# Graph layer on one core: the shared slot's matmul over 128 partitions, all four PSUM copies on ScalarE

## The chip, the cores and the metric

The kernel runs on one core of a Trainium2 chip. The metric is the device time of one execution in microseconds (us). A core has TensorE (matmuls, PE; its weight loads are PEld), VectorE (DVE), ScalarE (ACT), GpSimd (POOL) and SyncE (SP), which run side by side and meet at semaphores, and 16 DMA engines.

## What is computed

A graph layer with normalization in front, over N = 100000 nodes of D = 96 features and E = 150000 edges sorted by target. 100000 of the edges are self loops; the other 50000 are called far here.

```python
h = jnp.maximum(_layernorm(x, axis=-1), 0.0)
messages = h[src] @ W + b
out = jax.ops.segment_sum(messages, dst, num_segments=num_nodes)
deg = jnp.clip(segment_sum(ones, dst), 1.0, None)
x = x + out / deg[:, None]
```

## The kernel before

**Preparation** (the first 80 us or so). The 50000 far edges are packed into a list, and from it a table of source rows and one of targets is made, for every group of nodes (`src_table`, `tgt_table`). The function `gnn_layer` holds all of it; VectorE, GpSimd and TensorE take part.

**The loop.** Nodes go in windows of 384 (`WINDOW`, three tiles of 128 rows), windows in pairs (a bank of each pair is even or odd), and four windows are one step (`GROUP = 4`); there are 66 steps (`STEPS`), whose buffers turn in a ring of three (`RING`). The first three and the last three steps are written out, those between run in a hardware loop. The far edges of one pair of windows fill up to 448 places: three slots of 128 rows of its own, and one half, 64 partitions, of a slot that both pairs share. So a step has seven slots (`GS`): 0 to 2 for the first pair, 3 to 5 for the second, and slot 6 (`SHARED`), whose partitions 0 to 63 belong to the first pair and 64 to 127 to the second.

What a step does, engine by engine:

- SyncE loads x (`x_in`) and stores the results (`y`), two halves each.
- GpSimd gathers the source rows of the seven slots into `x_far` with one indirect DMA per slot (L507), up to two steps ahead; before it starts a step's gathers it waits for `h_ready`, three steps back.
- VectorE takes the statistics of the own rows (L566) and the gathered rows (L749), makes the hit matrices (`hits`, `compare`, L769: 1 where a column's node is the row's target), computes scale and shift of the normalization (L788, L794), copies window 1's sums out of PSUM (`copy_zT`, L803), and finishes: the reciprocal of the degree (L814) and y = sums * reciprocal + x (L824). All of it is for the next step except the copy and the finish. The order is written out in `body` of the vector block: targets, statistics, degrees of the step before (second half), hits of window 0, finish of the step before, `copy_zT`, hits of window 1, inverse, shift with the hits of window 2, degrees (first half), hits of window 3, finish (first half).
- ScalarE normalizes: `h` = Relu(scale * x + shift), twelve instructions for own rows (L987) and seven for gathered ones (L981), then copies the sums of windows 0, 2 and 3 out of PSUM (L961). In each window w it normalizes that window's rows and then copies window w - 1. One square root (L965) stands in window 2.
- TensorE sums per window (`sums`): three transposes of h into a PSUM bank (L1057), and onto them the far rows by hit matrices. Even windows have two such matmuls (L1063, 360 columns; L1064, 216), odd windows three: L1069, 264 columns; L1071, 384; and L1072 for the shared slot, 150 columns, which reads 64 partitions of h and hit3 only. Then comes `product` of the window before, six matmuls in the trace (L1082), which needs the copy zT. Every f32 matmul is two passes, each with its own weight load, so the trace has it twice.

The compare of hit3 (in `early_hits`, a == 0) is made once per step, in the hits of window 1, for both pairs together: partitions of the first half hold the first pair's hits, those of the second half the second pair's. `node3` holds the node numbers that it compares with. Semaphores that matter below: `z_ready` (sums done), `zT_copied` (VectorE's copy done), `zT_ready` (ScalarE's copies done), `hits_ready`, `h_ready`, `gathered` and `c_pool` (constants made by GpSimd).

Of the kernel before, what the change touches and what calls it, by code (L numbers as in the profile page):

```python
# [24 lines left out]
P = 128  # L25
# [15 lines left out]
TILES = 3  # L41
WINDOW = TILES * P
# [12 lines left out]
FAR_SLOTS = ((0, 1), (2, SHARED), (3, 4), (5,))  # L55
DVE_COPY = 1
RING = 3
TABLE_ROWS = 66
TESTS = 6


# [5 lines left out]
def gnn_layer(nc, x, src, dst, W, b, out):  # L67
# [27 lines left out]
    with ExitStack() as ctx:  # L95
# [13 lines left out]
        node2 = sb("node2", [P, TILES, P])  # L109
        node3 = sb("node3", [P, TILES, P - SKIP3])  # L110
        Waug = sb("Waug", [A, A])
# [17 lines left out]
        hit2 = sb("hit2", [P, RING, PAIRS_STEP, TILES, P])  # L129
        hit3 = sb("hit3", [P, RING, TILES, P - SKIP3])  # L130
        zT = sb("zT", [A, GROUP, WINDOW])
# [14 lines left out]
        zT_ready = sem("zT_ready")  # L146
        zT_copied = sem("zT_copied")
        m_ready = sem("m_ready")
# [238 lines left out]
        def _(pool):  # L387
            C = 0

            def link(ins):  # L390
# [46 lines left out]
                      allow_small_or_imprecise_dtypes=True).then_inc(c_pool, 1)  # L437
            pool.iota(node3[:, :, :], [[1, TILES], [TILES, P - SKIP3]], base=WINDOW + TILES * SKIP3,
                      channel_multiplier=0, allow_small_or_imprecise_dtypes=True).then_inc(c_pool, 1)
            link(pool.memset(later[:, :], 1.0))  # L440
# [94 lines left out]
        def _(dve):  # L535
# [205 lines left out]
            broken = edges_broken(dve)  # L741
            dve.wait_ge(c_pool, 10)

# [27 lines left out]
            def early_hits(r, w):  # L771
                a, bank = divmod(w, 2)
                if bank == 0:
                    compare(hit0[:, r, a], node0[:, :, :], r, FULL * a)
                elif a == 0:
                    compare(hit3[:, r], node3[:, :, :], r, SHARED)

# [12 lines left out]
            def shift(it, r):  # L790
# [4 lines left out]
                                         op0=ALU.mult, op1=ALU.mult).then_inc(ln_ready, 1)  # L795

            def copy_zT(it, r, first):
                s = it * RING + r
                dve.wait_ge(z_ready, s * GROUP + DVE_COPY + 1)
                if not first:  # L800

                    dve.wait_ge(m_ready, (s - 1) * GROUP + DVE_COPY + 1)
                dve.tensor_copy(zT[:, DVE_COPY, :], ps[0:A, DVE_COPY, 0:WINDOW]).then_inc(zT_copied, 1)  # L803

# [35 lines left out]
            def body(it, first, last):  # L840

                for r in range(RING):
                    before = (it, r - 1) if r > 0 else (it - 1, RING - 1)
                    after = (it, r + 1) if r < RING - 1 else (it + 1, 0)
                    old = r > 0 or not first
                    new = r < RING - 1 or not last
                    if new:
                        targets(*after)
                        own_statistics(*after)
                        far_statistics(*after).then_inc(stats_ready, 1)  # L850
                    if old:
                        degrees(*before, 1)
                    if new:
                        hits(*after, 0)
                    if old:
                        finish(*before, 1)
                    copy_zT(it, r, first and r == 0)
                    if new:
                        hits(*after, 1)
                    if new:  # L860
                        inverse(*after)
                        early_hits(after[1], 2)
                        shift(*after)
                        late_hits(after[1], 2)
                    degrees(it, r, 0)
                    if new:
                        early_hits(after[1], 3)
                    if new:
                        late_hits(after[1], 3)
                    finish(it, r, 0)  # L870
# [58 lines left out]
        def _(act):  # L929
# [24 lines left out]
            def copy_zT(s, w, first):  # L954
                if w == DVE_COPY:
                    return
                act.wait_ge(z_ready, s * GROUP + w + 1)
                if not first:

                    act.wait_ge(m_ready, (s - 1) * GROUP + w + 1)  # L960
                act.activation(zT[:, w, :], ps[0:A, w, 0:WINDOW], ACT.Copy).then_inc(zT_ready, 1)  # L961
# [44 lines left out]
        def _(pe):  # L1006
# [13 lines left out]
            pe.wait_ge(w_loaded, 32)  # L1020
            pe.wait_ge(c_pool, 12)
            for g in range(BLOCKS):
# [19 lines left out]
            def zT_taken(s, w):  # L1042

                if w == DVE_COPY:
                    pe.wait_ge(zT_copied, s + 1)
                else:
                    pe.wait_ge(zT_ready, s * (GROUP - 1) + w + (w < DVE_COPY))

            def sums(s, r, w, first):
# [17 lines left out]
                else:  # L1067
                    mine = slice(a * HALF, (a + 1) * HALF)
                    pe.matmul(Z[:, :, 0:END1], h[:, r, k + 1, :],  # L1069
                              hit1[:, r, a, MID0:].rearrange("p (t n) -> p t n", t=TILES), start=False, stop=False)  # L1070
                    pe.matmul(Z[:, :, :], h[:, r, k + 2, :], hit2[:, r, a], start=False, stop=False)  # L1071
                    pe.matmul(Z[:, :, SKIP3:], h[mine, r, GT + SHARED, :], hit3[mine, r],  # L1072
                              start=False, stop=True).then_inc(z_ready, 1)
# [60 lines left out]
```

## Time and profile before

| | us |
|---|---|
| median of 3 runs | 709.03 (708.98 to 709.59) |
| profiled execution | 708.48 |
| its span, first to last instruction | 706.6 |
| TensorE busy | 620.7 |
| VectorE busy | 647.3 |
| ScalarE busy | 564.3 |
| GpSimd busy | 505.9 |
| mean granted TensorE clock | 0.943 |

A page of the profile gives each engine's busy time and share of the span, the chain of work that ended last, followed back from the last instruction, and the costliest groups of instructions by line, with the idle time in front of them and what ended it ("issue" where nothing that the profile shows did). A timeline gives start and length of instructions, those of one line that follow each other merged into one row with their count. Instructions of one engine overlap in part: the start of the next one after a row tells what it cost, its length tells when its result was there. Profile lines such as L1072 are lines of the kernel before.

### The profile page before, as it was taken

The page shows a single profiled execution, that of the slowest core. Times are in us where ns is not written, and L with a number is a line of the kernel's source. Part 1 is how long each engine was busy: PE and PEld are TensorE (multiplying, and loading weights), DVE is VectorE, ACT ScalarE, POOL GpSimd, SP SyncE. Part 2 cuts the span into 40 slices and gives each one's busy share as a digit, 9 for nine tenths or more (in the row PEclk, how much of TensorE's full clock was granted, in tenths as well). Part 3 has the DMA queues.
Part 4 walks back from the last instruction along what each step waited for, and adds up shares of the span by engine and source line. Part 5 has one row for each costly group of instructions (what it writes and reads, how often), then busy time and mean ns, then how long its engine had stood idle before and what let it go on. Part 6 is the DMA issues. An engine that isn't in the chain of part 4 may idle for free.

```text
span 706.6 us, 15443 instructions
## 1 busy us (share of the span) xinstructions
PE 620.7 (88%) x3744; PEld 465.4 (66%) x3744; DVE 647.3 (92%) x2642; ACT 564.3 (80%) x1534; POOL 505.9 (72%) x517
## 2 busy tenths in 40 slices
PE   2000099999999999999999999999999999999997
PEld 2000077777777777777777777777777777777775
DVE  6993779999999999999999999999999999999994
ACT  3000189999999999999999999999999999999985
POOL 6184677777777777777777777777777777777740
PEclk9555589999999999999999999999999999999999
DMA  7013135665555655556555556555555555555551
GB/s 238 5 29 92 31 81 166 173 170 169 151 164 169 173 167 156 162 165 172 170 169 157 155 167 173 166 153 163 167 172 170 167 156 162 164 172 167 155 143 69
DMA packets 89068, 105.41 MB, mean 149 GB/s; under 512 B 13046, under 2 KB 80630, under 8 KB 89050
## 3 DMA queue, kind: packets, MB, share of 16 engines
q1 hardware_dynamic: 72630, 79.11, 36.9%
q0 software_dynamic: 16000, 24.90, 15.3%
q10 hardware_dynamic: 420, 1.21, 0.5%
q8 instruction: 5, 0.08, 0.1%
q14 instruction: 13, 0.11, 0.0%
HBM read 64.35 MB, written 40.81 MB: 149 GB/s over the span
## 4 chain that ended last, share of the span: by engine, by line
PE 87%; DVE 7%; DMA 2%; POOL 1%; issue 1%; ACT 0%; SPq 0%; DVEq 0%; POOLq 0%
PE ps L1082 28%; PE ps L1057 12%; PE ps L1071 12%; PE ps L1063 11%; PE ps L1069 8%; PE ps L1072 8%; PE ps L1064 7%; DVE key L620 2%; DVE found L615 2%; POOL x_far L507 1%; DMA e_src<-in_src_dram 1%; DMA wpairs<-packed,start_i 1%; DMA packed<-pairs,rank_i 0%; DMA x_far<-in_x_dram,src_table 0%; DVE hit L769 0%
## 5 line engine op out<-in xcount | busy, mean ns | idle before, releaser
L507 POOL DMA_INDIRECT x_far<-in_x_dram,src_table x462 | 468.0, 1013 | 147.2 <-issue 140.5
L987 ACT ACTIVATE h<-x_in,ln 128x96 f32<-128x96 f32 x792 | 310.0, 458 | 0.0
L1082 PE MATMUL ps<-Waug,zT 97*128 97x97 f32 x1584 | 226.5, 279 | 0.0
L1082 PEld LDWEIGHTS ps<-Waug,zT 97*128 97x128 f32 x1584 | 206.6, 191 | 26.3 <-issue 23.9
L981 ACT ACTIVATE h<-x_far,ln 128x96 f32<-128x96 f32 x462 | 192.0, 458 | 2.5 <-DVE ln L794 2.5
L824 DVE SCALAR_TENSOR_TENSOR y<-ps,recip,x_in 128x96 f32<-128x96 f32 x792 | 189.4, 307 | 0.2
L769 DVE TENSOR_SCALAR hit<-node,far_n 128x360 f32<-128x360 f32 (+3 forms) x462 | 179.2, 412 | 0.1
L961 ACT ACTIVATE zT<-ps 97x384 f32<-97x384 f32 x198 | 95.9, 484 | 60.0 <-PE ps L1064 46.4
L1057 PE MATMUL ps<-ident,h 128*97 128x128 f32 x792 | 131.1, 274 | 9.7 <-ACT h L987 9.7
L566 DVE BATCH_NORM_STATS2 stats<-x_in 128x6 f32<-128x192 f32 x396 | 110.4, 348 | 0.0
L1071 PE MATMUL ps<-hit,h 128*97 128x384 f32 x264 | 106.7, 486 | 0.0
L1057 PEld LDWEIGHTS ps<-ident,h 128*97 128x97 f32 x792 | 96.0, 165 | 10.0 <-ACT h L987 9.9
L1063 PE MATMUL ps<-hit,h 128*97 128x360 f32 x264 | 102.1, 469 | 0.0
L1072 PEld LDWEIGHTS ps<-hit,h 64*97 64x97 f32 x264 | 32.0, 158 | 75.4 <-issue 75.4
L1069 PE MATMUL ps<-hit,h 128*97 128x264 f32 x264 | 80.8, 388 | 0.0
L749 DVE BATCH_NORM_STATS2 stats<-x_far 128x6 f32<-128x192 f32 x264 | 75.1, 348 | 6.0 <-DMA x_far<-in_x_dram,src_table 5.7
L1064 PE MATMUL ps<-hit,h 128*97 128x216 f32 x264 | 70.2, 348 | 0.0
L1064 PEld LDWEIGHTS ps<-hit,h 128*97 128x97 f32 x264 | 43.5, 165 | 36.9 <-issue 0.6
L1072 PE MATMUL ps<-hit,h 64*97 64x150 f32 x264 | 65.1, 327 | 0.0
L1071 PEld LDWEIGHTS ps<-hit,h 128*97 128x97 f32 x264 | 43.4, 164 | 15.6 <-issue 0.3
L814 DVE RECIPROCAL recip<-ps 128x6 f32<-128x6 f32 x132 | 25.7, 195 | 28.4 <-PE ps L1082 24.3
L1028 PE MATMUL ps<-ident,wedge 66*128 66x66 f32 x12 | 2.2, 323 | 55.3 <-DVEq L691 55.3
(123 smaller groups left out, 306.8 us busy)
## 6 DMA issues: line engine op xcount, KB each, us to landing
x_in<-in_x_dram SPq DMA_DIRECT2D x132, 288.0 KB
out_dram<-y SPq DMA_DIRECT2D x132, 288.0 KB, 3.3
x_far<-in_x_dram,src_table POOLq DMA_INDIRECT x462
packed<-zeros ACTq DMA_DIRECT2D x3, 394.7 KB
e_dst<-in_dst_dram SPq DMA_DIRECT2D x1, 525.0 KB, 4.7
e_src<-in_src_dram SPq DMA_DIRECT2D x1, 525.0 KB, 5.6
packed<-pairs,rank_i POOLq DMA_INDIRECT x12, 3.2
wpairs<-packed,start_i POOLq DMA_INDIRECT x6, 4.5
```

Of the source, the lines that this page charges most:

```text
L507: pool.indirect_dma_start(out=x_far[:, r, t, :], out_offset=None, in_=x, in_offset=bass.IndirectOffsetOnAxis(ap=src_table[:, s, t:t + 1], ...
L769: return dve.tensor_scalar(out, nodes, far_n[:, r, slot:slot + 1], None, ALU.is_equal)
L824: last = dve.scalar_tensor_tensor(out=y[:, r, w0 + w, t * D:t * D + D], in0=M[:, w, t, 0:D], scalar=recip[:, half, w, t:t + 1], in1=x_in[: ...
L981: act.activation(h[:, r, k, 0:D], x_far[:, r, slot, :], ACT.Relu, bias=L[:, 2, k:k + 1], scale=L[:, 1, k:k + 1])
L987: done = act.activation(h[:, r, k, 0:D], x_in[:, r, w, t * D:t * D + D], ACT.Relu, bias=L[:, 2, k:k + 1], scale=L[:, 1, k:k + 1])
L1057: pe.matmul(ps[0:A, w, t * P:(t + 1) * P], h[:, r, w * TILES + t, :], ident[:, :], start=(t == 0), stop=False, is_transpose=True)
L1063: pe.matmul(Z[:, :, 0:END0], h[:, r, k, :], hit0[:, r, a], start=False, stop=False)
L1064: pe.matmul(Z[:, :, SKIP1:], h[:, r, k + 1, :], hit1[:, r, a, 0:MID0].rearrange("p (t n) -> p t n", t=TILES), start=False, stop=True).then ...
L1069: pe.matmul(Z[:, :, 0:END1], h[:, r, k + 1, :], hit1[:, r, a, MID0:].rearrange("p (t n) -> p t n", t=TILES), start=False, stop=False)
L1071: pe.matmul(Z[:, :, :], h[:, r, k + 2, :], hit2[:, r, a], start=False, stop=False)
L1072: pe.matmul(Z[:, :, SKIP3:], h[mine, r, GT + SHARED, :], hit3[mine, r], start=False, stop=True).then_inc(z_ready, 1)
L1082: last = pe.matmul(ps[:, 4 + w, t * A:(t + 1) * A], zT[:, w, t * P:(t + 1) * P], Waug[:, :], start=True, stop=True)
```

## The change

The hit matrix of the shared slot gets a copy for each pair. `node3` becomes [128, 2, 3, 50]; in its copy a, the partitions of the other half are set to 0.5 (`NOWHERE`), which no target equals, so that the compare, now over 300 columns, gives zeros there. L1072 then reads all 128 partitions of the slot in both pairs: the rows of the other pair meet zeros. VectorE's `copy_zT` and its semaphore go; ScalarE copies window 1 as it does the others, after it has normalized window 2's rows. GpSimd makes one constant more before the loop, and VectorE two memsets and a wait.

```diff
-DVE_COPY = 1
+NOWHERE = 0.5
-        node3 = sb("node3", [P, TILES, P - SKIP3])
+        node3 = sb("node3", [P, PAIRS_STEP, TILES, P - SKIP3])
-        hit3 = sb("hit3", [P, RING, TILES, P - SKIP3])
+        hit3 = sb("hit3", [P, RING, PAIRS_STEP, TILES, P - SKIP3])
...
-            pool.iota(node3[:, :, :], [[1, TILES], [TILES, P - SKIP3]], base=WINDOW + TILES * SKIP3,
-                      channel_multiplier=0, allow_small_or_imprecise_dtypes=True).then_inc(c_pool, 1)
+            for a in range(PAIRS_STEP):
+                pool.iota(node3[:, a], [[1, TILES], [TILES, P - SKIP3]], base=WINDOW + TILES * SKIP3,
+                          channel_multiplier=0, allow_small_or_imprecise_dtypes=True).then_inc(c_pool, 1)
...
-            dve.wait_ge(c_pool, 10)
+            dve.wait_ge(c_pool, 11)
+            for a in range(PAIRS_STEP):
+                link(dve.memset(node3[(1 - a) * HALF:(2 - a) * HALF, a], NOWHERE))
+            settle()
...
-                    compare(hit3[:, r], node3[:, :, :], r, SHARED)
+                    compare(hit3[:, r], node3[:, :, :, :], r, SHARED)
...
-            def copy_zT(it, r, first):
-                s = it * RING + r
-                dve.wait_ge(z_ready, s * GROUP + DVE_COPY + 1)
-                if not first:
-
-                    dve.wait_ge(m_ready, (s - 1) * GROUP + DVE_COPY + 1)
-                dve.tensor_copy(zT[:, DVE_COPY, :], ps[0:A, DVE_COPY, 0:WINDOW]).then_inc(zT_copied, 1)
...
-                    copy_zT(it, r, first and r == 0)
...
-                if w == DVE_COPY:
-                    return
...
-                if w == DVE_COPY:
-                    pe.wait_ge(zT_copied, s + 1)
-                else:
-                    pe.wait_ge(zT_ready, s * (GROUP - 1) + w + (w < DVE_COPY))
+                pe.wait_ge(zT_ready, s * GROUP + w + 1)
...
-                    mine = slice(a * HALF, (a + 1) * HALF)
...
-                    pe.matmul(Z[:, :, SKIP3:], h[mine, r, GT + SHARED, :], hit3[mine, r],
+                    pe.matmul(Z[:, :, SKIP3:], h[:, r, GT + SHARED, :], hit3[:, r, a],
```

## Rows read from the trace of the kernel before

**Rows 1.** The page: the span, and busy time by engine.
```profile
span 706.6 us, 15443 instructions
...
PE 620.7 (88%) x3744; PEld 465.4 (66%) x3744; DVE 647.3 (92%) x2642; ACT 564.3 (80%) x1534; POOL 505.9 (72%) x517
```

**Rows 2.** The page: the chain that ended last, shares of the span by engine.
```profile
PE 87%; DVE 7%; DMA 2%; POOL 1%; issue 1%; ACT 0%; SPq 0%; DVEq 0%; POOLq 0%
```

**Rows 3.** Busy us (instructions) in ten steps; last: granted clock, DMA share, GB/s.
```profile
200.00:292.53 92.53, 92.53 (x561) 69.24 (x560) 89.11 (x351) 83.95 (x231) 71.16 (x71) 1.00 0.59 165
```

**Rows 4.** TensorE's timeline, half a step: start us, length us, what, count.
```profile
405.24 0.49 PE L1057 MATMUL ps<-ident,h 128*97 128x128 f32 x3
405.56 0.77 PE L1063 MATMUL ps<-hit,h 128*97 128x360 f32 x2
406.17 0.53 PE L1064 MATMUL ps<-hit,h 128*97 128x216 f32 x2
406.54 0.81 PE L1082 MATMUL ps<-Waug,zT 97*128 97x97 f32 x6
407.18 0.49 PE L1057 MATMUL ps<-ident,h 128*97 128x128 f32 x3
...
407.95 0.81 PE L1071 MATMUL ps<-hit,h 128*97 128x384 f32 x2
408.69 0.49 PE L1072 MATMUL ps<-hit,h 64*97 64x150 f32 x2
409.12 0.91 PE L1082 MATMUL ps<-Waug,zT 97*128 97x97 f32 x6
409.86 0.49 PE L1057 MATMUL ps<-ident,h 128*97 128x128 f32 x3
```

**Rows 5.** The page's groups: busy us, mean ns, idle before and its releaser.
```profile
L1072 PEld LDWEIGHTS ps<-hit,h 64*97 64x97 f32 x264 | 32.0, 158 | 75.4 <-issue 75.4
```

**Rows 6.** ScalarE's timeline around two of its copies.
```profile
406.77 0.47 ACT L961 ACTIVATE zT<-ps 97x384 f32<-97x384 f32 x1
407.14 0.81 ACT L981 ACTIVATE h<-x_far,ln 128x96 f32<-128x96 f32 x2
...
411.36 0.49 ACT L961 ACTIVATE zT<-ps 97x384 f32<-97x384 f32 x1 [0.68 <-PE ps L1064]
```

**Rows 7.** VectorE's timeline: the copy and the compares behind it.
```profile
409.61 0.54 DVE L803 COPY zT<-ps 97x384 f32<-97x384 f32 x1
410.07 0.61 DVE L769 TENSOR_SCALAR hit<-node,far_n 128x150 f32<-128x150 f32 x2
410.61 0.26 DVE L788 RECIPROCAL ln<-ln 128x19 f32<-128x19 f32 x1
...
411.10 0.64 DVE L769 TENSOR_SCALAR hit<-node,far_n 128x480 f32<-128x480 f32 x1
```

**Rows 8.** GpSimd's timeline: gathers in four places.
```profile
123.20 1.50 POOL L507 DMA_INDIRECT x_far<-in_x_dram,src_table  x1 [0.30 <-issue]
...
296.54 1.12 POOL L507 DMA_INDIRECT x_far<-in_x_dram,src_table  x1 [0.30 <-issue]
...
299.22 1.18 POOL L507 DMA_INDIRECT x_far<-in_x_dram,src_table  x1 [0.30 <-issue]
...
408.82 0.94 POOL L507 DMA_INDIRECT x_far<-in_x_dram,src_table  x1 [0.30 <-issue]
410.07 1.43 POOL L507 DMA_INDIRECT x_far<-in_x_dram,src_table  x1 [0.30 <-issue]
```

**Rows 9.** Step 0's last gather, and the first far statistics of steps 0, 1, 65.
```profile
80.82 0.94 POOL L507 DMA_INDIRECT x_far<-in_x_dram,src_table  x1 [0.30 <-issue]
...
83.22 1.15 DVE L749 BATCH_NORM_STATS2 stats<-x_far 128x6 f32<-128x192 f32 x4 [2.06 <-DMA x_far<-in_x_dram,src_table]
...
92.02 1.15 DVE L749 BATCH_NORM_STATS2 stats<-x_far 128x6 f32<-128x192 f32 x4 [3.19 <-DMA x_far<-in_x_dram,src_table]
...
683.77 0.88 DVE L749 BATCH_NORM_STATS2 stats<-x_far 128x6 f32<-128x192 f32 x3
```

More of the change, by code:

```diff
@@ L146, in gnn_layer @@
         zT_ready = sem("zT_ready")
-        zT_copied = sem("zT_copied")
         m_ready = sem("m_ready")
@@ L1020, in _ @@
             pe.wait_ge(w_loaded, 32)
-            pe.wait_ge(c_pool, 12)
+            pe.wait_ge(c_pool, 13)
             for g in range(BLOCKS):
```

## The prediction

> **What bounds the kernel now.** First the page's busy shares and the chain that ended last: VectorE is busy 92%, TensorE 88%, ScalarE 80% [rows 1], but the chain runs through TensorE for 87% of the span [rows 2]. Next the busy times over ten loop steps (from 92.02 to 683.77 are 64 steps [rows 9], 9.25 us each, of four windows): TensorE 92.53 of 92.53, VectorE 89.11, ScalarE 83.95, and the granted clock is 1.00 [rows 3]. So VectorE has 0.34 us free per step, ScalarE 0.86, TensorE none. Its timeline shows what fills it [rows 4]. Two even-window sums take 0.61 us (360 columns) and 0.37 (216); the slope is 0.24/(2*144) = 0.83 ns a column and pass. At that slope the two passes of 384 columns take 0.65 us, and those of 150 columns 0.26. The trace has 0.74 (407.95 to 408.69) and 0.43 (408.69 to 409.12), and the six product matmuls behind them take 0.74 where the six of the other window take 0.64. These are the two passes of the shared slot's matmul L1072, with its neighbours: 0.09 + 0.17 + 0.10 = 0.36 us are lost around it, every second window. Its weight loads are the only ones with a large idle time in front that no semaphore ended, 75.4 us in 132 windows [rows 5]. What sets this line apart is that it has 64 rows (`mine`); all others have 97 or 128, and going from 128 rows to 97 (L1064 to L1082) costs nothing in rows 4.
>
> **TensorE after the change.** L1072 reads 128 rows. Taken at the slope, the odd window loses 0.36 us, and the step goes from 9.25 to 9.25 - 2*0.36 = 8.53. Weights of 97 columns in front of a 150-column pass don't bind: three 128-column transposes, each with its own 97-column weights, start 0.11 us apart [rows 4], under the 0.13 of such a pass. Bounds: nothing gained if the stall hangs on something else of that line, 0.36 if on its rows; I take 0.36, since only rows differ and all three gaps adjoin the same matmul. Alone this would be 66*0.72 = 48 us.
>
> **VectorE.** It loses the copy L803: 409.61 to 410.07, 0.46 us from its start to the next one's [rows 7]. The compare into hit3 doubles from 150 to 300 columns. It stands in a pair of compares of 150 and 384 columns that takes 0.54 us (410.07 to 410.61), so 150 columns more cost 0.15 at that rate, fixed costs included; nothing at the least. Sum: 8.91 - 0.46 + 0.15 = 8.60, bounds 8.45 and 8.60. The two memsets of node3 and the wait behind them stand before the first gathered rows are read; there VectorE sits idle 2.06 us for the gather at 83.22 [rows 9], so they cost nothing, and 0.5 us at most if that cover were gone. The second iota on GpSimd (a few tenths) lies in the first 12 us, ahead of GpSimd waits that are longer: nothing.
>
> **ScalarE.** It gains one copy L961 per step: 0.37 us to the next start (406.77 to 407.14), 0.49 alone [rows 6]. Busy 8.40 per step becomes 8.77 to 8.89. Of the 8.40 some is the tail of an instruction in front of a wait (0.68 us of idle sits before one copy [rows 6]), which overlaps when nothing is waited for: 19 normalizations at 0.36, four copies at 0.37 and one square root at 0.2 make 8.5. So ScalarE's own floor is between 8.5 and 8.9. What stands behind the added wait (z_ready of window 1) are window 3's four normalizations, for which TensorE's sums wait; between those two sums TensorE has products, sums and products, about 2.6 us, against 0.5 + 4*0.36 + 0.1 = 2.0 on ScalarE. It is hidden, with 0.6 us to spare.
>
> **GpSimd, which is what comes next.** It issues seven gathers per step, each 1.25 us after the last (408.82 to 410.07): 7*1.25 = 8.75 us, more than the 8.53 of TensorE and the 8.60 of VectorE. Now there is room: in each step one gather takes 1.43 us, not 0.94 [rows 8], while VectorE runs the row of SBUF-to-SBUF compares from 410.07 to 411.74 [rows 7]. It ends at 411.50, 0.40 after the 480-column compare started, and so it does in step after step, so GpSimd is held by these compares and keeps VectorE's pace; where it meets them elsewhere it loses 0.24 (1.18 us at 299.22), less, or nothing. After the change GpSimd can't be ahead any more: VectorE waits for the last gather to land, as in the start of the loop, where the last issue ends at 81.76 and the statistics start at 83.22, 1.46 later, and the next ones 8.80 after that [rows 9]. This fixes where compares and gathers meet. With the copy gone the row of compares begins 3.5 us after the statistics; the gathers start 0.10, 1.35, 2.60 and 3.85 us after them. The third is early enough, the fourth starts about 0.35 us into the compares, where the stalls of rows 8's second kind were met. I take 0.15 a step, bounds 0 and 0.56 (1.50 - 0.94, the longest of the loop but for its first [rows 8]): 8.90 us.
>
> The Trainium skill names this (SBUF — State Buffer, section SBUF: two separate sides): a VectorE instruction in a two-port mode takes the port pair that it shares with GpSimd for its whole length, and descriptors of GpSimd-issued DMAs wait for it. The 1.43 us beside the compares agrees with that; by the rule a longer hit3 compare speaks against this change, and if every meeting cost the whole stall, the sum would end at no gain.
>
> **The sum.** First statistics at 83.22; the last at 683.77 [rows 9], 65 steps; then 22.8 us to the end of the 706.6 span [rows 1]. In that tail TensorE still passes two to five stalls of 0.36; I take 1.5 us off. Span = 83.2 + 65*8.90 + 21.3 = 683.0. The profiled execution took 708.48, 1.9 more than its span: 684.9, say 685. The median of the runs, 709.03, is 0.5 above the profiled one, less than a measurement can tell.
>
> **Rivals.** (a) ScalarE becomes the bound: it carries what VectorE gave up. For it: 8.40 + 0.37 to 0.49 is above TensorE's 8.53. Against: part of it is tails. A step of 8.80 to 8.89 gives 83.2 + 65*8.85 + 21.3 + 1.9 = 682, between 678 and 684. The Trainium skill advises to use both ScalarE and VectorE for emptying PSUM (TensorEngine Tiling, section PSUM Bottleneck), which is this rival.
> (b) The gathers keep the full stall, since compares and gathers again meet at the worst point: 8.75 + 0.50 to 0.56 = 9.25 to 9.31, so 708 to 712, no change to a little slower. The chain would have moved from TensorE to GpSimd. For it: the stall was 0.49 or more in most steps before. Against: then GpSimd was free to run ahead into it; now landing times set the meeting.
> (c) Slower: the same, and a second meeting at the two compares 1.3 us after the statistics, where a gather starts at 1.35; the longest one that the trace has there is 1.12 us, 0.18 over [rows 8]. A step of 8.75 + 0.56 + 0.18 = 9.49 gives 83.2 + 65*9.49 + 22.8 + 1.9 = 725. It decides once the stalls sum to more than 9.25 - 8.75 = 0.50 us a step, about 0.02 more with the tail's credit.
> (d) The gap around L1072 has another cause than its rows: TensorE stays at 9.25, the copy moved is worth nothing, 709.
>
> **How the numbers follow.** Gathers set a step of 8.75 to 9.17: 0.58. (a): 0.24. (b): 0.08. (c): 0.05. (d): 0.05. The likeliest gives 685. The low end, 674, is GpSimd without any stall, 83.2 + 65*8.75 + 21.3 + 1.9 = 675, and one more for the rounding of 1.25. The high end, 702, is a step of 9.17, a stall of 0.42. That leaves out (b), (c), (d) and little else. A measurement of this kernel can tell about 0.2% (1.4 us) from no change; with (b) split over the line, faster 0.85, same 0.08, slower 0.07.
>
> **What would show it.** TensorE: from L1071 to L1072 0.65 us, L1072 0.26, no idle "issue" time before the loads of L1072. If L1072 still has it, (d). GpSimd at 1.25 us without pauses and VectorE's far statistics (L749) waiting for the DMA into x_far: the forecast; its long gathers counted give the stall. ScalarE with no idle time and TensorE waiting for h or zT: (a). A TensorE busy share that falls while the span falls too is expected in both; a clock that falls to the lower level with it would make the forecast wrong upwards.

## The result, and the profile after

| | before | after |
|---|---|---|
| median, us | 709.02 (6 runs) | 697.38 (695.91 to 701.21, 6 runs) |
| ratio | 1 | 0.9836, 95% interval 0.9807 to 0.9865 |
| profiled execution, its span | 708.48, 706.6 | 698.92, 697.1 |

The change makes the kernel 1.6% faster. The forecast was 685 with 674 to 702: the time lies in the range, but the gain is 11.6 us where 24 were forecast. The mean granted clock is 0.943 in both. In the changed kernel the lines move: L1057 is now L1046, L1063 L1052, L1064 L1053, L1069 L1057, L1071 L1059, L1072 L1060 and L1082 L1070; L749 is L752, L769 L772, L814 L809, L824 L819; L961 is L953, L981 and L987 are L973 and L979. The gathers are L507 in both.

The page after: busy times, the chain by engine, and six groups (busy us, mean ns, idle before and who ended it). They answer to [rows 1, 2, 5] and, for L953, to the page's group of ScalarE's copies.

```profile
PE 586.1 (84%) x3744; PEld 482.0 (69%) x3744; DVE 607.3 (87%) x2578; ACT 583.6 (84%) x1600; POOL 498.6 (72%) x518
...
POOL 32%; PE 23%; issue 13%; ACT 11%; DMA 10%; DVE 9%; POOLq 0%; SPq 0%; DVEq 0%; ACTq 0%
...
L507 POOL DMA_INDIRECT x_far<-in_x_dram,src_table x462 | 460.9, 998 | 147.3 <-issue 134.2
...
L953 ACT ACTIVATE zT<-ps 97x384 f32<-97x384 f32 x264 | 126.4, 479 | 3.7 <-PE ps L1060 2.3
L1046 PEld LDWEIGHTS ps<-ident,h 128*97 128x97 f32 x792 | 95.2, 164 | 41.6 <-ACT h L979 25.8
L752 DVE BATCH_NORM_STATS2 stats<-x_far 128x6 f32<-128x192 f32 x264 | 75.5, 348 | 42.5 <-DMA x_far<-in_x_dram,src_table 41.7
L1060 PEld LDWEIGHTS ps<-hit,h 128*97 128x97 f32 x264 | 43.5, 165 | 42.2 <-issue 42.2
L1053 PEld LDWEIGHTS ps<-hit,h 128*97 128x97 f32 x264 | 43.5, 165 | 36.9 <-issue 0.6
```

The chain has left TensorE (87% before, 23% now) for GpSimd's gathers and their transfers. VectorE waits 41.7 us in all for gathered rows, and TensorE's transposes wait behind ScalarE, which waits behind VectorE. How full the gathers are can be read from the mean of L507: seven of them, each with 0.305 us behind it (the mean over the loop), are 7*(0.998 + 0.305) = 9.12 us a step. The statistics of step 3 and of step 65 are 62*9.11 us apart; before it was 9.25. So GpSimd makes no further pause. The weight loads of L1060 still have 42.2 us of idle "issue" time in front of them, not none as the prediction's sign against rival (d) wanted. Before it was 75.4 [rows 5]. L1053, at the same place in the even windows, has 36.9 in both kernels, so what is left isn't peculiar to this line; the matmuls' starts settle the question.

TensorE's timeline over one odd window in the changed kernel answers to [rows 4].

```profile
371.12 0.49 PE L1046 MATMUL ps<-ident,h 128*97 128x128 f32 x3
371.45 0.61 PE L1057 MATMUL ps<-hit,h 128*97 128x264 f32 x2
371.89 0.81 PE L1059 MATMUL ps<-hit,h 128*97 128x384 f32 x2
372.54 0.42 PE L1060 MATMUL ps<-hit,h 128*97 128x150 f32 x2
372.79 0.81 PE L1070 MATMUL ps<-Waug,zT 97*128 97x97 f32 x6
373.44 0.49 PE L1046 MATMUL ps<-ident,h 128*97 128x128 f32 x3
```

From L1059 to L1060 it takes 0.65 us (0.74 before), L1060 0.25 (0.43), the products 0.65 (0.74 before, behind L1072). That is the 0.36 us of the working. What bounds the kernel stands in two other timelines. First GpSimd's and VectorE's around steps 30 and 31.

```profile
353.52 0.95 POOL L507 DMA_INDIRECT x_far<-in_x_dram,src_table  x1 [0.30 <-issue]
354.78 0.95 POOL L507 DMA_INDIRECT x_far<-in_x_dram,src_table  x1 [0.30 <-issue]
356.03 0.95 POOL L507 DMA_INDIRECT x_far<-in_x_dram,src_table  x1 [0.30 <-issue]
357.28 1.06 POOL L507 DMA_INDIRECT x_far<-in_x_dram,src_table  x1 [0.30 <-issue]
358.65 1.34 POOL L507 DMA_INDIRECT x_far<-in_x_dram,src_table  x1 [0.30 <-issue]
...
362.80 0.95 POOL L507 DMA_INDIRECT x_far<-in_x_dram,src_table  x1 [0.30 <-issue]
...
356.00 1.15 DVE L752 BATCH_NORM_STATS2 stats<-x_far 128x6 f32<-128x192 f32 x4
357.07 0.18 DVE L809 RECIPROCAL recip<-ps 128x6 f32<-128x6 f32 x1
357.16 0.75 DVE L772 TENSOR_SCALAR hit<-node,far_n 128x360 f32<-128x360 f32 x2
...
359.18 0.70 DVE L772 TENSOR_SCALAR hit<-node,far_n 128x300 f32<-128x300 f32 x2
...
360.28 0.46 DVE L772 TENSOR_SCALAR hit<-node,far_n 128x480 f32<-128x480 f32 x1
...
366.40 0.36 DVE L752 BATCH_NORM_STATS2 stats<-x_far 128x6 f32<-128x192 f32 x1 [1.81 <-DMA x_far<-in_x_dram,src_table]
```

Two gathers are held, 0.12 and 0.40 us: one that started 0.1 us after a pair of compares did (357.16), one 0.5 us before the row of compares (359.18 on). And the last gather of step 31 ends at 363.75, but VectorE's statistics start at 366.40, 2.65 us later; those of step 30, whose last gather ended at 354.47 (353.52 + 0.95), started at 356.00, 1.53 later. SyncE's timeline tells these two apart.

```profile
354.49 0.38 SPq L329 DMA_DIRECT2D x_in<-in_x_dram  x1
...
363.10 0.39 SPq L329 DMA_DIRECT2D x_in<-in_x_dram  x1
363.69 0.39 SPq L333 DMA_DIRECT2D out_dram<-y  x1
```

At 363.10 the load of half a step's x is issued before the last gather has been (363.75), at 354.49 just behind it. It is so through the whole loop: each of the 20 waits of more than 1 us (steps 4 to 65) follows a load issued 0.17 to 0.74 us before the last gather's end, and in front of the 15 shorter ones it came later, at 0.15 us before that end or behind it. So it looks as if VectorE, where it is early with its finish, pushes back with its own release of the load the gather that it needs next, and then waits 1.8 us. held_after, below, tests this.

### The profile page after: what moved, and what is told of

Same layout as the page of the kernel before. It is cut to its first block, busy times and chain, and to the rows that moved or that the text cites. A ratio compares the mean times of both kernels' runs of the same rounds, so it can differ in the third digit from the quotient of the medians.

```text
span 697.1 us, 15306 instructions
## 1 busy us (share of the span) xinstructions
PE 586.1 (84%) x3744; PEld 482.0 (69%) x3744; DVE 607.3 (87%) x2578; ACT 583.6 (84%) x1600; POOL 498.6 (72%) x518
## 4 chain that ended last, share of the span: by engine, by line
POOL 32%; PE 23%; issue 13%; ACT 11%; DMA 10%; DVE 9%; POOLq 0%; SPq 0%; DVEq 0%; ACTq 0%
POOL x_far L507 32%; DMA x_far<-in_x_dram,src_table 8%; ACT h L979 7%; PE ps L1070 7%; PE ps L1046 4%; PE ps L1059 3%; PE ps L1052 3%; DVE key L620 2%; ACT h L973 2%; PE ps L1057 2%; DVE found L615 2%; PE ps L1053 2%; DVE stats L752 2%; PE ps L1060 1%; ACT zT L953 1%
## 5 line engine op out<-in xcount | busy, mean ns | idle before, releaser
L507 POOL DMA_INDIRECT x_far<-in_x_dram,src_table x462 | 460.9, 998 | 147.3 <-issue 134.2
L979 ACT ACTIVATE h<-x_in,ln 128x96 f32<-128x96 f32 x792 | 309.8, 457 | 0.0
L1070 PE MATMUL ps<-Waug,zT 97*128 97x97 f32 x1584 | 213.0, 270 | 0.0
L1070 PEld LDWEIGHTS ps<-Waug,zT 97*128 97x128 f32 x1584 | 209.5, 192 | 2.5
L973 ACT ACTIVATE h<-x_far,ln 128x96 f32<-128x96 f32 x462 | 192.0, 458 | 2.5 <-DVE ln L797 2.5
L819 DVE SCALAR_TENSOR_TENSOR y<-ps,recip,x_in 128x96 f32<-128x96 f32 x792 | 189.1, 306 | 0.2
L772 DVE TENSOR_SCALAR hit<-node,far_n 128x360 f32<-128x360 f32 (+3 forms) x462 | 175.3, 404 | 0.0
L1046 PE MATMUL ps<-ident,h 128*97 128x128 f32 x792 | 137.3, 282 | 35.6 <-ACT h L979 35.6
L953 ACT ACTIVATE zT<-ps 97x384 f32<-97x384 f32 x264 | 126.4, 479 | 3.7 <-PE ps L1060 2.3
L1046 PEld LDWEIGHTS ps<-ident,h 128*97 128x97 f32 x792 | 95.2, 164 | 41.6 <-ACT h L979 25.8
L752 DVE BATCH_NORM_STATS2 stats<-x_far 128x6 f32<-128x192 f32 x264 | 75.5, 348 | 42.5 <-DMA x_far<-in_x_dram,src_table 41.7
L1059 PE MATMUL ps<-hit,h 128*97 128x384 f32 x264 | 107.4, 489 | 0.0
L1052 PE MATMUL ps<-hit,h 128*97 128x360 f32 x264 | 102.1, 469 | 0.0
L1057 PE MATMUL ps<-hit,h 128*97 128x264 f32 x264 | 80.8, 388 | 0.0
L1060 PEld LDWEIGHTS ps<-hit,h 128*97 128x97 f32 x264 | 43.5, 165 | 42.2 <-issue 42.2
L1053 PE MATMUL ps<-hit,h 128*97 128x216 f32 x264 | 70.2, 348 | 0.0
L1053 PEld LDWEIGHTS ps<-hit,h 128*97 128x97 f32 x264 | 43.5, 165 | 36.9 <-issue 0.6
L1060 PE MATMUL ps<-hit,h 128*97 128x150 f32 x264 | 55.3, 291 | 0.0
L1059 PEld LDWEIGHTS ps<-hit,h 128*97 128x97 f32 x264 | 43.5, 165 | 15.6 <-issue 0.3
L957 ACT ACTIVATE ln<-stats,eps 128x19 f32<-128x19 f32 x66 | 20.8, 315 | 30.0 <-DVE stats L752 29.8
```

The costliest lines, as they stand in the source:

```text
L507: pool.indirect_dma_start(out=x_far[:, r, t, :], out_offset=None, in_=x, in_offset=bass.IndirectOffsetOnAxis(ap=src_table[:, s, t:t + 1], ...
L772: return dve.tensor_scalar(out, nodes, far_n[:, r, slot:slot + 1], None, ALU.is_equal)
L819: last = dve.scalar_tensor_tensor(out=y[:, r, w0 + w, t * D:t * D + D], in0=M[:, w, t, 0:D], scalar=recip[:, half, w, t:t + 1], in1=x_in[: ...
L973: act.activation(h[:, r, k, 0:D], x_far[:, r, slot, :], ACT.Relu, bias=L[:, 2, k:k + 1], scale=L[:, 1, k:k + 1])
L979: done = act.activation(h[:, r, k, 0:D], x_in[:, r, w, t * D:t * D + D], ACT.Relu, bias=L[:, 2, k:k + 1], scale=L[:, 1, k:k + 1])
L1046: pe.matmul(ps[0:A, w, t * P:(t + 1) * P], h[:, r, w * TILES + t, :], ident[:, :], start=(t == 0), stop=False, is_transpose=True)
```

## The experiments

Stalls below are (mean of L507 - 0.944)*7 in us per step, which leaves in the slow first gather (1.76 us); 0.944 is what a gather takes that nothing holds. The step is the time from the statistics of step 3 to those of step 65 over 62. Ratios are to the kernel before, run beside each kernel, with 95% intervals; kernels whose intervals overlap can't be told apart. The kernel before has a step of 9.25 us, an L507 mean of 1013 ns and stalls of 0.48. In all kernels with seven gathers but copy_only the step is 8.74 us, 7*(0.944 + 0.305), plus the stalls, to 0.05 us: there GpSimd issues all but without a pause.

| kernel | median us | ratio | step us | L507 mean ns | stalls |
|---|---|---|---|---|---|
| after | 697.38 | 0.9836 (0.9807, 0.9865) | 9.11 | 998 | 0.38 |
| copy_only | 709.41 | 1.0 (0.9985, 1.0015) | 9.25 | 984 | 0.28 |
| rows_only | 687.51 | 0.9688 (0.9664, 0.9712) | 8.94 | 974 | 0.21 |
| padded | 689.03 | 0.9709 (0.9693, 0.9725) | 8.94 | 975 | 0.22 |
| six_gathers | 670.42 | 0.945 (0.9421, 0.948) | 8.64 | 1015 | (six a step) |
| rows_six | 672.32 | 0.9466 (0.9442, 0.949) | 8.65 | 988 | (six a step) |
| tiny_compares | 676.04 | 0.953 (0.95, 0.9559) | 8.71 | 947 | 0.02 |
| short_stores | 695.17 | 0.9806 (0.9789, 0.9822) | 9.05 | 989 | 0.32 |
| held_after | 704.57 | 0.9924 (0.991, 0.9939) | 9.24 | 1013 | 0.48 |
| held_rows | 706.33 | 0.9952 (0.9939, 0.9964) | 9.25 | 1014 | 0.49 |
| spread_after | 694.43 | 0.9784 (0.9768, 0.9801) | 9.03 | 987 | 0.30 |
| spread_rows | 699.3 | 0.9862 (0.9846, 0.9879) | 9.11 | 997 | 0.37 |
| half_spread | 701.09 | 0.9867 (0.9841, 0.9892) | 9.19 | 1003 | 0.41 |
| half_spread_held | 702.4 | 0.9895 (0.9881, 0.991) | 9.21 | 1009 | 0.46 |
| placed | 693.16 | 0.9747 (0.9722, 0.9772) | 9.00 | 981 | 0.26 |
| placed_held | 693.69 | 0.9776 (0.9746, 0.9806) | 8.94 | 972 | 0.20 |
| before_six | 710.7 | 1.0007 (0.9993, 1.0022) | 9.26 | 989 | (six a step) |

### Each half of the change alone: rows_only and copy_only

rows_only is the kernel before with the 128 rows and the doubled hit3, and with VectorE's copy as it was.

```diff
-                    mine = slice(a * HALF, (a + 1) * HALF)
-                    pe.matmul(Z[:, :, SKIP3:], h[mine, r, GT + SHARED, :], hit3[mine, r],
+                    pe.matmul(Z[:, :, SKIP3:], h[:, r, GT + SHARED, :], hit3[:, r, a],
```

> The kernel before with the first half of the change alone: the shared slot's matmul reads 128 partitions, hit3 is made for each half, and VectorE keeps its copy of window 1's sums. Theory (gathers held up by compares): TensorE falls to 8.53 us a step as in the whole change, VectorE needs 8.91 + 0.15 = 9.06, the gathers 8.75 plus about 0.4 of stalls = 9.1 to 9.15; so 697 to 700 us, all or nearly all of the change's gain. Rival (VectorE's copy is the rest of the bound): VectorE never gets below 9.06 and its waits come on top, 9.2 a step, 704 us or more.

copy_only is the kernel after with those lines as before.

> The kernel after with L1072's matmul back on 64 partitions and one hit3 for both halves: only the copy is moved from VectorE to ScalarE. Theory: TensorE keeps its 0.36 us twice a step, 9.25 us a step, 708 to 710 us. Rival (the gain comes from a lighter VectorE): the step falls with VectorE's 8.45, to about 9.1, 698 us.

copy_only does nothing, 709.41, as the theory had it: with the 64-row matmul in place a lighter VectorE is worth nothing. rows_only gave 687.51, which neither theory had: the first half of the change alone gains 21.5 us, and the second half gives 10 of them back. That was the question for the rest.

### The gathers: tiny_compares and six_gathers

tiny_compares makes each compare on one column from step 3 on, so it leaves the hit matrices undone.

```diff
+                if not whole[0]:
+                    one = (slice(None),) + (slice(0, 1),) * (len(nodes.shape) - 1)
+                    out, nodes = out[one], nodes[one]
```

> The kernel after whose compares (L772) work on one column instead of 150 to 480 from step 3 on; instructions, waits and all seven gathers stay. Theory: no gather takes longer than 0.95 us, the step is seven gathers, 8.75 us, 674 to 678 us; the 0.38 us of stalls per step are the difference from the kernel after. Rival (landing times or ScalarE set the step): it stays at 8.9 to 9.1, 685 to 697 us, although no gather is held.

six_gathers leaves out the gather of slot 6 from step 3 on.

```diff
-                for t in range(GS):
+                for t in range(GS if s < RING else SHARED):
```

> The kernel after without the gather of slot 6 from step 3 on (that slot's rows stay those of the first three steps; the rest of the work is all there). Theory: six gathers need 7.5 us plus at most 0.5 of stalls, the next floor shows, which TensorE (8.53), VectorE (8.6) and ScalarE (8.5 to 8.9) share: 8.6 to 8.7 a step, 663 to 671 us. Rival (ScalarE with four copies is the bound already): 8.85 to 8.95, 680 to 687 us. Rival (the late landing of a gather sets the step, not the issue): landings stay late, 690 us or more.

GpSimd's group and the engines' busy times from 200 to 600 us (TensorE, its weight loads, VectorE, ScalarE, GpSimd), first tiny_compares:

```profile
L507 POOL DMA_INDIRECT x_far<-in_x_dram,src_table x462 | 437.4, 947 | 147.7 <-issue 133.5
...
200.00:600.00 400.00, 398.12 (x2575) 329.15 (x2574) 315.55 (x1563) 397.67 (x1104) 302.48 (x321) 1.00 0.66 175
```

The same window of six_gathers:

```profile
200.00:600.00 400.00, 400.00 (x2594) 331.46 (x2593) 377.14 (x1574) 399.91 (x1112) 281.94 (x277) 1.00 0.64 170
```

Without compares no gather is held (947 ns), and the step is 8.71 us. With one gather less TensorE is never idle and ScalarE neither, at 8.64; the chain that ended last runs through TensorE for 84% of the span. Both results are within the times that the gather theory had. So under the gathers lies a floor of 8.64. TensorE's own share of it is 8.52 where nothing is waited for (in this trace 1.93 us for an even window and 2.33 for an odd one, twice); the rest is its transposes' wait for ScalarE's h. The 9.11 of the kernel after are gathers and their stalls. The seven compares of a step cost GpSimd 0.38 us and so the kernel 21 us.

### Did the gathers bind before, and what is the moved copy worth without them: before_six, rows_six

The same edit on the kernel before, and on rows_only.

> The kernel before with six gathers a step instead of seven from step 3 on (slot 6 keeps the rows of the first three steps). Theory: TensorE bound the kernel before, 9.25 us a step, 708 to 710 us, no change. Rival (gathers with their stalls set the pace before as well): 700 us or less.

> The kernel with 128 rows in L1072 and the copy left on VectorE, with six gathers a step. Theory (with gathers out of the way, VectorE at 8.88 us a step is the bound, so there the moved copy is worth its 0.24 us a step against the 8.64 of the kernel after with six gathers): 8.88 a step, 684 to 687 us. Rival (ScalarE's fourth copy costs as much as VectorE's saves): 670 us, as the other.

before_six: 710.7 us, no change. The gathers did not bind the kernel before. rows_six came at 672.32, not at the 684 to 687 that I expected: VectorE's busy time there is 399.95 of 400, but at 8.65 us a step, so VectorE's own work with the copy is 8.65 at most (the chain runs through TensorE for 84%, as in six_gathers), and the 8.88 that I took as its own contained waiting for gathers. The moved copy is worth 1.9 us at most (670.42 against 672.32, two runs each, with steps of 8.64 and 8.65) where gathers don't bind; where they do, it costs 10. ScalarE's fourth copy is not what costs it, since ScalarE carries it in six_gathers too.

### More work on VectorE instead of the copy: padded

The kernel after, with two scalar_tensor_tensors more in the second finish, into a tile that nobody reads. Nothing is left out.

```diff
+                for t in range(2 * half):
+                    dve.scalar_tensor_tensor(
+                        out=pad[:, t], in0=M[:, 0, t, 0:D], scalar=recip[:, half, 0, t:t + 1], ...)
```

> The kernel after, all of its work kept, with two more scalar_tensor_tensors of 96 columns (0.45 us, result thrown away) on VectorE per step, where the kernel before had its copy. ScalarE still makes all four copies. Theory (VectorE's pace decides where compares meet gathers and when the loads and stores are issued; ScalarE's fourth copy is harmless): added work makes it faster, 8.9 to 8.95 us a step as with the copy left on VectorE (8.935), 686 to 690 us. Rival (the fourth copy on ScalarE costs the 10 us between the kernel after and the one with the copy left on VectorE): 697 us or slower.

689.03: 0.45 us of useless work per step makes the kernel 8.4 us faster, to within 1.5 us of rows_only, with ScalarE still making all four copies. So the second half of the change costs what it costs because it takes time out of VectorE, not because it adds it to ScalarE.

VectorE's and GpSimd's timeline of rows_only shows a step as most of them are there (54 of 62 take 8.7 to 8.9 us). Rows as above.

```profile
254.14 1.13 DVE L754 BATCH_NORM_STATS2 stats<-x_far 128x6 f32<-128x192 f32 x4
255.28 0.77 DVE L774 TENSOR_SCALAR hit<-node,far_n 128x360 f32<-128x360 f32 x2
...
257.32 0.54 DVE L808 COPY zT<-ps 97x384 f32<-97x384 f32 x1
257.78 0.78 DVE L774 TENSOR_SCALAR hit<-node,far_n 128x300 f32<-128x300 f32 x2
...
255.81 1.05 POOL L509 DMA_INDIRECT x_far<-in_x_dram,src_table  x1 [0.30 <-issue]
257.16 0.94 POOL L509 DMA_INDIRECT x_far<-in_x_dram,src_table  x1 [0.30 <-issue]
258.41 0.97 POOL L509 DMA_INDIRECT x_far<-in_x_dram,src_table  x1 [0.31 <-issue]
```

The row of compares starts 3.64 us after the statistics (254.14 to 257.78), in the kernel after 3.18 (356.00 to 359.18). Here the gathers start in the middle between rows and lose 0.14 us; there one starts 0.5 us ahead of the row and loses 0.40. Over steps 3 to 65 a gather is held by more than 0.35 us 27 times in the kernel after, twice in rows_only and never in padded, and the stalls alone, 0.38 against 0.21, are 62*0.17 = 10.5 us, the whole difference of the two medians (9.9). In rows_only VectorE waits for a landing only 3 times from 200 to 600 us, in the kernel after 17 times.

### The late landings: short_stores, held_after, held_rows

short_stores writes a third of each row's bytes and leaves the rest of the output out.

> The kernel after whose stores write a third of the rows' bytes (only the first 96 columns of 288 of each partition's window row leave; the rest of the output is not written). Theory: the last gather lands 1.5 us after its issue also where it took 2.6, VectorE's long waits go, but the issue of gathers with its stalls still sets the step: 8.95 to 9.1, 687 to 697 us. Rival (late landings set the step): all of it goes, 8.75 to 8.8, 675 to 679 us.

In held_after and held_rows SyncE waits for the next step's seven gathers before it issues the first half's load and store; nothing is left out.

```diff
                             sp.wait_ge(y_ready, s * 2 - 1 + half)
+                        if half == 0:
+                            sp.wait_ge(gathered[(r + 1) % RING], (it + (r == RING - 1)) * (16 * GS) + 16 * GS)
                         load(s + 2, (r + 2) % RING, half)
```

> The kernel after, in which SyncE waits until all seven gathers of the next step have landed before it issues the first half's load and store. Theory (a load or store issued before the last gather's end pushes that gather's landing from 1.5 to 2.6 us, and the long waits of VectorE come from it): no landing over 1.6 us, VectorE waits 0.3 to 0.4 us in nearly every step instead of 1.8 in every third, 8.95 to 9.05 us a step, 687 to 694 us. Rival (the late landings only reflect VectorE's own delays): landing times stay, 697 us.

> The kernel with the copy left on VectorE and the same wait on SyncE. Theory: its occasional steps of 10.1 us after a late landing go, 8.88 to 8.90 us a step, 683 to 686 us, the best of all. Rival (SyncE's wait delays loads that VectorE then waits for): 688 us or more.

short_stores came at 695.17, 2 us under the kernel after, which the intervals don't tell apart: late landings stayed (15 of 63 statistics still started over 2.4 us after the last gather, 20 of 63 in the kernel after), so smaller stores alone don't take them away. The wait on SyncE does: GpSimd's, SyncE's and VectorE's timeline of held_after.

```profile
310.65 0.94 POOL L509 DMA_INDIRECT x_far<-in_x_dram,src_table  x1 [0.30 <-issue]
...
313.27 0.39 SPq L329 DMA_DIRECT2D x_in<-in_x_dram  x1
...
313.09 1.15 DVE L754 BATCH_NORM_STATS2 stats<-x_far 128x6 f32<-128x192 f32 x4 [0.81 <-DMA x_far<-in_x_dram,src_table]
...
316.27 0.70 DVE L774 TENSOR_SCALAR hit<-node,far_n 128x300 f32<-128x300 f32 x2
...
314.39 1.04 POOL L509 DMA_INDIRECT x_far<-in_x_dram,src_table  x1 [0.30 <-issue]
315.74 1.34 POOL L509 DMA_INDIRECT x_far<-in_x_dram,src_table  x1 [0.31 <-issue]
```

Issued after the landing, the load disturbs nothing: statistics start 1.5 to 1.7 us after the last gather (311.59 to 313.09) in nearly every step. That part of the theory holds. But the time went up, to 704.57 and 706.33, where I expected 687 to 694 and 683 to 686. With every landing on time VectorE sits at the same place behind the gathers, and in held_after that place costs 0.1 to 0.2 and 0.40 us in most steps (0.40 in 52 of 62), which are then 9.3 us long. This is the rival (b) of the prediction, made to happen in each step. In the kernel after the late landings throw VectorE out of that place every third step; removing them made it permanent. Going by these two kernels, the late landings are not what makes the kernel after slow: with them its stalls are 0.38, without them 0.48. VectorE did not wait for x_in in held_after or held_rows, so delayed loads are not the reason.

### Where the compares stand: spread_after, spread_rows, half_spread, half_spread_held, placed, placed_held

The same instructions on VectorE in other orders. In the spread kernels no compare stands next to another, and those of windows 2 and 3 come after the first half's degrees.

> The kernel after with the same instructions on VectorE in another order: every compare stands alone between two finishing instructions out of PSUM, none next to another; scale and shift of the normalization come before window 2's and 3's compares. Theory: a gather is held by at most one compare, 0 to 0.15 us of stalls per step, 8.75 to 8.9 us a step, 675 to 685 us. Rival (the sum of compare time in a step counts, not their row): stalls stay near 0.38 a step, 697 us.

> The same order of compares with the copy of window 1 left on VectorE (behind the finish of the step before). Theory: VectorE's own work, about 8.85 us a step, is the bound, gathers are hardly held: 8.85 to 8.95, 682 to 688 us, so slower than the spread order without the copy by up to 7 us: once the stalls are gone, the moved copy pays. Rival: no difference from the copy kept in the old order, 687.5 us, and none between the two spread kernels.

half_spread leaves window 2's compares in front of those degrees.

> The kernel after with the compares of hit0, hit1 and hit3 (first pair) between finishing instructions, and those of window 2 left in front of the first half's degrees, so that VectorE's path from TensorE's products to the far statistics is as short as in the kernel after. Theory (the 9.03 us of the full spread come from that path, 0.5 us longer, and not from stalls alone): stalls of 0.1 to 0.3 a step and 8.85 to 9.0 us, 681 to 692 us. Rival (spreading compares brings nothing): 695 us or more.

> The same with SyncE's wait for the gathers: 8.8 to 8.95 us a step, 679 to 688 us, if late landings and rows of compares are what is left over the seven gathers' 8.73. If SyncE's wait brings nothing by itself, the time of the kernel without it.

spread_after is 3 us better than the kernel after, not 12 to 22. half_spread_held is 5 us slower, and spread_rows and half_spread, 2 and 4 us slower by their medians, can't be told from that kernel. All four expectations missed. Stalls stay at 0.3 to 0.46: a compare alone also holds a gather, by 0.1 to 0.29, and with compares all over the step some gather always meets one. In spread_after VectorE never waited for a landing; it waited 23.3 us in 400 for TensorE's products, which waited for ScalarE, which waited for the far statistics. But that ring doesn't set its pace: GpSimd makes no pause there, and 8.74 + 0.30 are the 9.03 us of its step.

placed and placed_held keep the compares in few groups and put the groups where a gather, if the last one lands in time, is between its sensitive places: two behind the far statistics, three after two finishing instructions, one after three more, and the last within the first half's finish.

```diff
+                        c[0]()
+                        c[1]()
+                    if old:
+                        degrees(*before, 1)
+                        finish(*before, 1, {2: c[2:5], 5: c[5:6]} if new else {})
```

> The kernel after with SyncE's wait for the gathers (so that each last gather lands 1.5 to 1.6 us after its end) and the compares put into the gaps that this leaves: two right behind the far statistics, three from 2.2 us after the statistics' start, one from 3.7 and one in the second finish. A gather then starts 0.05, 1.3, 2.55 and 3.8 us after the statistics' start and, as read from the trace, is held only by compares about 0.5 to 0.9 us after its own start. Theory (the meeting place is the cause): stalls of 0 to 0.2 us per step, 8.75 to 8.95 us a step, 677 to 688 us. Rival (whatever the order, stalls fill up to 0.3 to 0.5): 692 us or more.

> The same order without SyncE's wait. Theory: a landing that is late by 1.1 us moves the compares against the gathers, so it lies above placed_held, 685 to 695 us; if late landings do not occur in this order it is the same as placed_held.

The profiled execution of placed_held has the least stalls of all kernels with full work, 0.20, with many steps between 8.75 and 8.9 us and some of 9.3. But it is the fastest of its six runs, which lie between 689.4 and 697.2 us; the kernel is no steadier, and its median is only some 4 us under that of the kernel after, above the 677 to 688 of the theory and where the rival had it. placed, 693.16, lies in its range but not above placed_held, as the theory wanted. In both placed kernels the statistics start some 3.9 us after the last gather, not at 1.5: VectorE fell out of the place that the order was made for. The claim that the meeting place sets the stalls is supported (the same seven compares give 0.20 to 0.49 us by where they stand against the gathers), the placement as a remedy isn't.

No kernel was faster than rows_only, 687.51, with all of the work: the change without its second half beats both kernels.

## Why the prediction was right and wrong

**TensorE's 0.36 us around the 64-row matmul: right.** Three gaps of 0.09, 0.17 and 0.10 us went, to 0.01 us of the working, with 128 rows as the only difference to TensorE's instructions; in rows_only, with the copy where it was, the matmul takes 0.25 us too, and in copy_only, with 64 rows, 0.42 to 0.43. So rival (d) fell. A rule of the Trainium skill fits (TensorEngine Tiling, section Key Properties): a change of the tiling mode drains TensorE. The trace agrees in that 0.36 us go for entering the 64-row form and leaving it; that this is a change of mode no run here shows.

**VectorE 8.60 (8.45 to 8.60): too high, and without consequence.** In six_gathers it is busy 377.14 us of 400 at 8.64 a step, so 8.15 a step; in the kernel after, where it waits for no landing, its statistics are 8.34 us apart (366.40 to 374.74), 0.18 of it a wait for TensorE's products. The doubled compare cost 0.07, not 0.15: the pair with it takes 0.61 us (359.18 to 359.79) where the old pair took 0.54 [rows 7]. And a 480-column compare takes 0.64 us [rows 7] only where a gather with about 0.4 us to go is running as it starts, otherwise 0.46 (360.28): that is a wait behind GpSimd of 0.18, which I had counted as work. It comes 60 times in 62 steps before and 22 times after. Some 0.2 us of the difference stays unexplained.

**ScalarE 8.5 to 8.9: right,** 8.64 at most, together with TensorE, where the gathers are out of the way. Rival (a) fell: with gathers in place ScalarE isn't the bound, and its fourth copy is harmless (padded).

**The gathers come next: right; their stall of 0.15 us a step: the step that failed.** It measured 0.38, within its bounds of 0 and 0.56. With it the step is 9.12 us from the first statistics to the last, not 8.90, and 65*0.22 = 14.3 us, less 0.3 for a tail that was 1.8 us shorter and not 1.5, is what lies between the 684.9 forecast for the profiled execution and its 698.92. What was wrong is the meeting place. The row of compares starts 3.2 us after the statistics, not 3.5, since a VectorE that comes late needn't wait for TensorE's degrees; so the gather at 2.65 us, which I called early enough, is the one that is held, by 0.40, and the next one isn't. The gather at 1.3 us is held by 0.12, the second meeting of rival (c), so a step behind a landing on time has stalls of 0.52. I also took the landing of 1.46 us of the first steps [rows 9] for all, where it is 2.5 to 2.9 in about a third of the steps. That error worked the other way: with every landing on time the stalls are 0.48 and the step 9.24 (held_after). So the mechanism was right and its size was not, and the time lies within the range only because its upper end allowed a stall of 0.42.

**VectorE's copy, costed as a gain of 0.46 us on an engine with room: wrong in its sign.** I asked what a lighter VectorE saves and not what it then does earlier: it meets the gathers at a worse place. That takes back 10 of the 21.5 us that the other half brought. It also issues loads ahead of the last gather, but no run shows that this costs anything by itself. Nor was the place designed in any of these kernels; rows_only came to a good one by luck.

The Trainium skill's rule (SBUF — State Buffer, section SBUF: two separate sides), that whichever of VectorE's two-port instructions and GpSimd comes first keeps the other out, agrees in both directions: 0.40 us on a gather, 0.18 on a compare. As a price for every meeting it would be too much: of the 227 gathers of the kernel after that overlap a compare in time (steps 3 to 65), 119 lose less than 0.03 us, and the most that one loses is 0.55. That it is a port that they share no run here shows; the runs show that compares hold gathers (none is held in tiny_compares).

## What to carry to other kernels

When the bound engine gets faster, take the next one's time from its issue rate and from its stalls at the place where it will now meet the others, and keep both ends of that in the forecast. Split a change with two parts before keeping it: here one part gained 21.5 us and the other gave 10 of them back, though each looks like relief. Work taken off an engine that isn't the bound isn't free if that engine's instructions hold up another engine or release transfers.

## What the runs showed of the hardware

- A matmul over 64 partitions between matmuls over 128 and 97 costs 0.36 us more, its neighbours' share included, than the same over 128, for two passes of 150 columns.
- A gather of 128 rows takes 0.944 us on GpSimd and the next starts 1.25 us after its start (seven in 8.71 us in tiny_compares); VectorE's compares hold it by up to 0.56 us in the kernel before (0.63 in held_rows), though no semaphore ties the two at that place. In the kernel before the stalls fill GpSimd's step, without any pause, up to the 9.25 us of the others.
- A compare of 480 columns takes 0.46 us, and 0.64 where a gather with 0.4 us to go is running as it starts.
- VectorE's wait for a gather ends 1.5 us after its issue does, and 2.65 when a load of 288 KB was issued 0.65 us before that end (363.10 against 363.75); with the load held back until the landing it is 1.5 to 1.7 in nearly every step (held_after).
- 0.45 us of added work per step on VectorE made the kernel 1.2% faster (padded, 689.03 against 697.38).
